# Attention products in 128x32 strips, with keys and weights spread into zeroed tiles, in a gated attention and feed-forward block

## The chip, the cores and the metric

The kernel runs on one core of one Trainium2 chip. The metric is the device time of one execution in microseconds (us); smaller is better. The profile names the engines: PE is TensorE (PEld its weight loads), DVE VectorE, ACT ScalarE, POOL GpSimd; SP issues most of the DMA transfers. All times are in us unless marked ns.

## The reference

The input x holds 1024 tokens (16 x 64) of 256 features; the context has the same shape. Attention runs *inside one token*, between its 16 heads: for each token the 16 query heads are scored against the 16 key heads of the same token.

```
ln(x)  = (x - mean) / sqrt(var + 1e-5)
Q = ln(x) Wq' + bq      K = ctx Wk' + bk      V = ctx Wv' + bv     (16 heads of 16)
weight[h, g] = softmax over g of ( Q[h] . K[g] )                   (16 x 16 per token)
attn[h]      = sum over g of weight[h, g] V[g]
x  = x + tanh(g_xattn) (attn Wo' + bo)
x  = x + tanh(g_ffn) bitlinear(relu(bitlinear(ln(x), w1)), w2)
```

`bitlinear` rounds each token's activations to 8 bits (scaled by the token's largest magnitude) and the weights to -1, 0 or 1 (scaled by the mean magnitude of the matrix). w1 is 1024 x 256, w2 256 x 1024. Everything up to the second layer norm is in float32.

## The kernel before, in words

The 1024 tokens are four groups (`i` or `m`, 0 to 3) of 256; a group is two halves of 128 tokens. Each engine has one list of calls, written out by hand at the end of its block (POOL L363 to L401, ACT L520 to L576, PE L695 to L774, DVE L939 to L1022). An engine works through its list in that order; semaphores (`wait_ge`, `then_inc`) tie the lists together. SP issues the loads in a fixed order (L223 to L251), then waits for each result and stores it. PSUM has eight banks, given out by lists such as `S_AT` and `P_AT` (L141 to L152), so a product also waits until its bank has been read out.

One group passes through these steps. PE makes keys, queries and values (`project`, L589: 128 tokens x 256 features, four products, eight records in the trace, since a float32 product shows as two). ACT copies them out of PSUM (`keys`, `queries`, `values`), POOL adds the biases (`key_bias`, `query_bias`, `value_bias`), and DVE transposes 32x32 blocks (`key_T`, `query_T`, `value_T`) into `k_t`, `q_t`, `v_t`. `first_stats` (DVE) and `first_rstd` (POOL) give the first layer norm.

`score(i)` (L622) then makes 32 products (64 records) of 32 rows x 128 columns. The array is used in four row parts `q`, each with its own 32 partitions of `q_t` and `k_t` and its own PSUM bank. A product's stationary operand holds four tokens, its moving operand 64 columns with the keys of the same four tokens. Of the 128 x 64 results only the blocks in which query token and key token are the same are used. So a group's scores fill four banks, and `scores` on ACT (L451) picks the used blocks in four copies of 32 partitions each, into `pr`.

```
for u in range(8):
    for q in range(4):
        part = slice(32 * q, 32 * q + 32)
        last = nc.tensor.matmul(ps[:, S_AT[i] + q, 64 * u:64 * u + 64], four_tokens(q_t[i % 3], part, u // 2, u % 2), ...
```

DVE subtracts the row maxima (`maxima`, `centred_scores`), ACT takes the exponent (`exponents`), DVE sums and inverts (`denominators`, `inverse`), POOL multiplies (`normalised`), and DVE transposes the weights into `p_t` (`weights_T`, L870). `weights_times_v(i)` (L633) has the same form as `score`: 64 records into four banks, and `weighted` on ACT (L465) picks the used blocks in four copies. DVE reorders them to tokens (`attention_rows`), PE transposes (`attention_T`), ACT copies (`aT`), PE multiplies with Wo (`outputs`), and DVE adds the residual (`second_residual`, into `x2`; POOL's `residual` has added the bias to it before) and takes the statistics (`second_stats`).

The feed-forward part follows: `second_rstd` (POOL), `centred` and `scaled` (ACT) and `token_maxima`, `token_scales` (DVE) round the tokens; PE transposes (`tokens_T`) and multiplies with w1 (`hidden`, per half); DVE takes the maximum of each token's 1024 hidden values (`hidden_scales`, L912); ACT scales and rounds (`hidden`, L506); PE transposes (`hidden_T`), ACT or DVE copies out, PE multiplies with w2 (`feed`) and DVE adds the result (`result`), which SP stores.

The two weight matrices are summed by ACT (`weight_sum`), PE adds the sums up (`weight_total`), DVE makes the scales (`weight_scales`, L815) and rounds both matrices (`round_weights`, L824, 128 x 2048 each), and ACT takes the signs (`ternary`), which `hidden` and `feed` need.

## Time and profile before

| | us |
|---|---|
| median of 3 runs | 88.26 (88.23 to 88.91) |
| the profiled execution, its own time | 88.58 |
| span in that profile | 86.6 |
| PE busy in the span | 75.5 |
| DVE busy in the span | 66.8 |
| ACT busy in the span | 62.5 |
| POOL busy in the span | 40.2 |

The span runs from the first to the last event of the program in the profile; the execution's own time has some more around it. Busy times are sums over stages that differ, so they say which engine does most and not which one sets the end. For that one reads the chain of work that ended last, and the busy times of stretches cut at the places where the chain changes its engine.

### The profile page before, as it was taken

The page shows a single profiled execution, that of the slowest core. Times are in us where ns is not written, and L with a number is a line of the kernel's source. Part 1 is how long each engine was busy: PE and PEld are TensorE (multiplying, and loading weights), DVE is VectorE, ACT ScalarE, POOL GpSimd, SP SyncE. Part 2 cuts the span into 40 slices and gives each one's busy share as a digit, 9 for nine tenths or more (in the row PEclk, how much of TensorE's full clock was granted, in tenths as well). Part 3 has the DMA queues.
Part 4 walks back from the last instruction along what each step waited for, and adds up shares of the span by engine and source line. Part 5 has one row for each costly group of instructions (what it writes and reads, how often), then busy time and mean ns, then how long its engine had stood idle before and what let it go on. Part 6 is the DMA issues. An engine that isn't in the chain of part 4 may idle for free.

```text
span 86.6 us, 2207 instructions
## 1 busy us (share of the span) xinstructions
PE 75.5 (87%) x848; PEld 59.0 (68%) x848; DVE 66.8 (77%) x137; ACT 62.5 (72%) x96; POOL 40.2 (46%) x84
## 2 busy tenths in 40 slices
PE   4999999999999999989967399987599599899950
PEld 1368887987988879978846187953376366578730
DVE  4441986858738997989689995599999999999760
ACT  0600205998599995999987997696999998998600
POOL 4009473574749825693930491386326836100000
PEclk9999999999999999999997556999999999999999
DMA  2978799999998000000000000000000001010414
GB/s 40 323 252 319 258 377 371 374 385 388 376 376 296 26 0 8 0 8 8 0 0 0 0 4 8 0 0 0 0 0 0 0 8 61 0 61 0 157 41 165
DMA packets 7305, 10.15 MB, mean 117 GB/s; under 512 B 768, under 2 KB 4480, under 8 KB 7296
## 3 DMA queue, kind: packets, MB, share of 16 engines
q1 hardware_dynamic: 6608, 9.51, 31.2%
q10 hardware_dynamic: 688, 0.53, 1.8%
q8 instruction: 6, 0.10, 0.5%
q14 instruction: 3, 0.02, 0.1%
HBM read 8.98 MB, written 1.05 MB: 116 GB/s over the span
## 4 chain that ended last, share of the span: by engine, by line
PE 56%; DVE 26%; ACT 6%; issue 5%; ACTq 2%; POOL 0%; DVEq 0%; POOLq 0%
PE ps L589 32%; DVE hmax L915 10%; PE ps L641 7%; PE ps L628 7%; PE ps L584 5%; ACT o_raw L472 5%; DVE x L887 4%; DVE st L893 3%; PE ps L691 2%; DVE hm L918 2%; ACTq L32 2%; DVE o_sb L932 2%; DVE am L900 2%; DVE hqT L926 1%; DVE top L905 1%
## 5 line engine op out<-in xcount | busy, mean ns | idle before, releaser
L589 PE MATMUL ps<-wo_sb,aT 128*128 128x256 f32 x32 | 9.7, 456 | 1.7 <-ACT aT L479 1.7
L472 ACT ACTIVATE o_raw<-ps 32x512 f32<-32x512 f32 x16 | 9.4, 586 | 1.8 <-PE ps L641 1.5
L458 ACT ACTIVATE pr<-ps 32x512 f32<-32x512 f32 x16 | 9.4, 588 | 1.4 <-PE ps L628 1.0
L510 ACT ACTIVATE hb<-ps,c,hf 128x1024 bf16<-128x1024 f32 x8 | 9.6, 1201 | 0.6 <-DVE hf L920 0.4
L915 DVE TENSOR_REDUCE hmax<-ps 128x1 f32<-128x1024 f32 x8 | 9.6, 1206 | 0.0
L691 PE MATMUL ps<-w_q,hqT 128*128 128x256 bf16 x64 | 8.0, 273 | 1.6 <-ACT hqT L517 0.9
L641 PEld LDWEIGHTS ps<-p_t,v_t 32*128 32x128 f32 x256 | 7.9, 191 | 2.0 <-DVE x L887 1.2
L641 PE MATMUL ps<-p_t,v_t 32*128 32x64 f32 x256 | 8.5, 279 | 0.9 <-DVE x L887 0.8
L589 PEld LDWEIGHTS ps<-wo_sb,aT 128*128 128x128 f32 x32 | 6.8, 225 | 3.3 <-ACT aT L479 2.2
L676 PE MATMUL ps<-w_q,xqT 128*128 128x512 bf16 x32 | 8.1, 379 | 1.0 <-DVE x L887 1.0
L628 PEld LDWEIGHTS ps<-k_t,q_t 32*128 32x128 f32 x256 | 7.9, 191 | 1.2 <-issue 1.2
L628 PE MATMUL ps<-k_t,q_t 32*128 32x64 f32 x256 | 8.6, 294 | 0.1
L589 PE MATMUL ps<-wv_sb,cv_sb 128*128 128x256 f32 x32 | 7.7, 385 | 0.3 <-ACT o_raw L472 0.3
L691 PEld LDWEIGHTS ps<-w_q,hqT 128*128 128x128 bf16 x64 | 5.9, 98 | 3.0 <-issue 1.1
L589 PE MATMUL ps<-wk_sb,ca_sb 128*128 128x256 f32 x32 | 7.8, 386 | 0.0
L589 PE MATMUL ps<-wq_c,xt_sb 128*128 128x256 f32 x32 | 7.6, 386 | 0.0
L326 POOL TENSOR_TENSOR pr<-pr,rden 128x512 f32<-128x512 f32 x4 | 4.2, 1057 | 6.4 <-DVE rden L868 6.4
L589 PEld LDWEIGHTS ps<-wk_sb,ca_sb 128*128 128x128 f32 x32 | 6.2, 198 | 1.2 <-issue 0.3
L589 PEld LDWEIGHTS ps<-wv_sb,cv_sb 128*128 128x128 f32 x32 | 5.9, 190 | 1.2 <-ACT o_raw L472 0.5
L317 POOL TENSOR_TENSOR v_pad<-v_raw,bv_sb 128x512 f32<-128x512 f32 x4 | 5.1, 1278 | 3.4 <-DMA bv_sb<-bv_dram 1.8
L589 PEld LDWEIGHTS ps<-wq_c,xt_sb 128*128 128x128 f32 x32 | 5.9, 190 | 0.9
L851 DVE STREAM_TRANSPOSE v_t<-v_pad 128x1024 f32<-128x1024 f32 x4 | 4.8, 1212 | 1.8 <-POOL v_pad L317 1.8
(94 smaller groups left out, 153.7 us busy)
## 6 DMA issues: line engine op xcount, KB each, us to landing
ca_sb<-ctxa_dram SPq DMA_DIRECT2D x4, 256.0 KB, 6.2
xa_sb<-xa_dram SPq DMA_DIRECT2D x4, 256.0 KB, 7.4
xt_sb<-xt_dram SPq DMA_DIRECT2D x4, 256.0 KB, 7.9
w_f<-w2T_dram SPq DMA_DIRECT2D x1, 1024.0 KB, 9.8
cv_sb<-ctxv_dram SPq DMA_DIRECT2D x4, 256.0 KB, 9.0
w_f<-w1T_dram SPq DMA_DIRECT2D x1, 1024.0 KB, 11.5
x<-xb_dram SPq DMA_DIRECT2D x4, 256.0 KB, 10.3
out_dram<-o_sb SPq DMA_DIRECT2D x8, 128.0 KB, 1.8
```

The lines of the kernel that those rows point to most:

```text
L317: nc.gpsimd.tensor_tensor(spread(v_pad[i % 2]), v_raw[i % 2][:].rearrange("p s (d g) -> p s d g", g=H), bv_sb[:].rearrange("p (d g) -> p d ...
L458: nc.scalar.activation(pr[i % 3][part].rearrange("p (q u) g -> p q u g", q=4), products[part, :, :, j, :], ACT.Copy).then_inc(s_ok, 1)
L472: nc.scalar.activation(o_raw[i % 2][part].rearrange("p h (j r) -> p h j r", j=4), products[part, :, :, :, u], ACT.Copy).then_inc(o_raw_ok, 1)
L510: nc.scalar.activation(hb[m % 2][:, half, :].rearrange("p (b n) -> p b n", b=2), ps_h[half][m], ACT.Identity, bias=c128[:], scale=hf[m][:, ...
L584: nc.tensor.matmul(ps[:, bank, :], ones_bf[:], ones_bf[:].unsqueeze(1).to_broadcast([P, 4, P]), start=True, stop=True)
L589: last = nc.tensor.matmul(rows2(bank)[:, s, :], tokens[:, k, s, :], w[:, k, :], start=(k == 0), stop=(k == KC - 1))
L628: last = nc.tensor.matmul(ps[:, S_AT[i] + q, 64 * u:64 * u + 64], four_tokens(q_t[i % 3], part, u // 2, u % 2), k_t[i % 3][part, :, 8 * (u ...
L641: last = nc.tensor.matmul(ps[:, P_AT[i] + j, 64 * n:64 * n + 64], four_tokens(v_t[i % 3], part, q, s), p_t[i % 2][part, 4 * q:4 * q + 4, 1 ...
L676: last = nc.tensor.matmul(ps_h[half][m][:, b, :], xqT[m % 2][:, k, half, :], w1_q[:, k, 512 * b:512 * b + 512], start=(k == 0), stop=(k == ...
L691: last = nc.tensor.matmul(ps_y[half][m], hqT[m % 2][:, half, k, :], w2_q[:, k, :], start=(k == 0), stop=(k == FC - 1))
L851: nc.vector.transpose(by_token(v_t[i % 3]), blocks(v_pad[i % 2])).then_inc(v_t_ok, 1)
L915: nc.vector.tensor_reduce(hmax[m][:, at], ps_h[half][m], AX.XY, ALU.max).then_inc(hmax_ok[half], 1)
```

## The change

The products change their form. A stationary operand is now one token: all 128 partitions of `q_t` (or `v_t`) by 32 columns. The moving operand is 128 partitions x 64 columns of a new tile `k_z` (or `p_z`), which is zero but for four blocks: partitions 32n to 32n + 31 hold, in part n, what `k_t` (or `p_t`) holds there. Each product writes 32 partitions of PSUM by 64 columns (`strip`), four strips lie side by side, and all 32 products of a group fill one bank with no unused blocks.

- `k_z` and `p_z` are cleared once by POOL (`clear_keys`, `clear_weights`; two of each, 128 x 2048). `p_z` lies where `xa_sb` and `ca_sb` were.
- Keys of groups 0 to 2 are spread into `k_z` by ACT, four copies of 32 x 512 for a group (`K_ACT`); keys of group 3 and the weights of all four groups are spread by four transfers each from SP, which stand in SP's list behind the last load (`P_ACT`).
- `scores` on ACT is gone: DVE's `maxima` and `centred_scores` read the bank itself. `weighted` is one copy of 128 x 512.
- `round_weights` moves from DVE to POOL.
- On ACT the key spreads stand behind `keys(1)`, `keys(2)` and `exponents(0)`; `exponents(3)` and `weighted(1)` come ahead of the first `ternary`. On SP the feed-forward matrix w2 is now the last load.
- The lists of all engines, the order of the loads, the bank lists and the waits are written anew; results go to `x2` in place of `o_sb`, and `hidden_T` of half 0 is copied out by ACT and that of half 1 by DVE, as before.

The core of the diff:

```diff
-        k_t = ring("k_t", [P, H, 32], 3)
+        k_t = ring("k_t", [P, 512], 2)
+        k_z = ring("k_z", [P, 4, 512], 2)
+        p_z = [early_xa, early_ca]
...
-        S_AT = [0, 0, 0, 4]
-        P_AT = [0, 4, 0, 0]
...
-        def four_tokens(tile, part, first, odd):
-
-            return tile[part, 256 * first + odd:256 * first + 256:2]
+        def one_token(tile, token):
+
+            first = 64 * (token // 2)
+            return tile[:, first + token % 2:first + 64:2]
+
+        def strip(bank, n, first):
+
+            return ps[32 * n:32 * n + 32, bank, first:first + 64]
...
+        K_ACT = [4, 4, 4, 0]
+        P_ACT = [0, 0, 0, 0]
...
+            def spread_keys(i):
+                sp.wait_ge(k_t_ok, i + 1)
+                if i < 2:
+                    sp.wait_ge(keys_cleared[i], 1)
+                else:
+                    sp.wait_ge(s_mm, i - 1)
+                for n in range(K_ACT[i], 4):
+                    part = slice(32 * n, 32 * n + 32)
+                    sp.dma_start(k_z[i % 2][part, n, :], k_t[i % 2][part, :]).then_inc(keys_spread[i], 16)
+
+            def spread_weights(i):
+                sp.wait_ge(p_t_ok, i + 1)
+                if i < 2:
+                    sp.wait_ge(weights_cleared[i], 1)
+                else:
+                    sp.wait_ge(pv_mm, i - 1)
+                for n in range(P_ACT[i], 4):
+                    part = slice(32 * n, 32 * n + 32)
+                    sp.dma_start(p_z[i % 2][part, n, :], p_t[i % 2][part, :]).then_inc(weights_spread[i], 16)
+
             def store(m, half):
                 sp.wait_ge(o_ok[half], m + 1)
-                sp.dma_start(out[m][:, half, :], o_sb[m][:, half, :]).then_inc(st_out[2 * m + half], 16)
+                sp.dma_start(out[m][:, half, :], x2[m][:, half, :]).then_inc(st_out[2 * m + half], 16)
...
+            sp.dma_start(w2_f[:], chunks(w2T)).then_inc(ld_w2, 16)
+            spread_weights(0)
+            spread_keys(3)
+            spread_weights(1)
+            spread_weights(2)
+            spread_weights(3)
+            store(0, 1)
...
+            def clear_keys(n):
+                nc.gpsimd.memset(k_z[n][:], 0.0).then_inc(keys_cleared[n], 1)
+
+            def clear_weights(n):
+                if n == 0:
+                    pool.wait_ge(st1_ok, 2 * NS)
+                else:
+                    pool.wait_ge(k_mm, NS)
+                nc.gpsimd.memset(p_z[n][:], 0.0).then_inc(weights_cleared[n], 1)
+
+            def round_weights(n, w, summed, rounded):
+                pool.wait_ge(wscaled, 2)
+                pool.wait_ge(summed, 1)
+                nc.gpsimd.tensor_scalar(w[:], w[:], wscale[:, n:n + 1], ROUND, ALU.mult, ALU.add).then_inc(rounded, 1)
...
+            clear_keys(0)
+            pads()
+            clear_keys(1)
             first_rstd(0)
-            pads()
+            key_bias(1)
             first_rstd(1)
-            key_bias(1)
+            first_rstd(2)
             query_bias(1)
-            first_rstd(2)
             key_bias(2)
+            clear_weights(0)
             query_bias(2)
+            clear_weights(1)
+            normalised(0)
+            key_bias(3)
+            value_bias(0)
             first_rstd(3)
-            value_bias(0)
+            normalised(1)
+            value_bias(1)
             query_bias(3)
-            normalised(0)
-            value_bias(1)
-            key_bias(3)
-            normalised(1)
             normalised(2)
+            residual(0)
             value_bias(2)
+            round_weights(0, w1_f, w1_abs_ok, w1_rounded)
+            round_weights(1, w2_f, w2_abs_ok, w2_rounded)
+            normalised(3)
             value_bias(3)
-            residual(0)
+            second_rstd(0)
             residual(1)
-            normalised(3)
-            second_rstd(0)
...
-            def scores(i):
-                act.wait_ge(s_mm, i + 1)
-                if i >= 3:
-                    act.wait_ge(p_t_ok, i - 2)
-                products = ps[:, S_AT[i]:S_AT[i] + 4, :].rearrange("p q (u j g) -> p q u j g", u=8, j=4)
-                for j in range(4):
-                    part = slice(32 * j, 32 * j + 32)
-                    nc.scalar.activation(pr[i % 3][part].rearrange("p (q u) g -> p q u g", q=4), products[part, :, :, j, :],
-                                         ACT.Copy).then_inc(s_ok, 1)
+            def spread_keys(i):
+                act.wait_ge(k_t_ok, i + 1)
+                if i < 2:
+                    act.wait_ge(keys_cleared[i], 1)
+                else:
+                    act.wait_ge(s_mm, i - 1)
+                for n in range(K_ACT[i]):
+                    part = slice(32 * n, 32 * n + 32)
+                    nc.scalar.activation(k_z[i % 2][part, n, :], k_t[i % 2][part, :], ACT.Copy).then_inc(k_z_ok, 1)
...
-                products = ps[:, P_AT[i]:P_AT[i] + 4, :].rearrange("p j (r u h) -> p h j r u", u=4, h=H)
-                for u in range(4):
-                    part = slice(32 * u, 32 * u + 32)
-                    nc.scalar.activation(o_raw[i % 2][part].rearrange("p h (j r) -> p h j r", j=4), products[part, :, :, :, u],
-                                         ACT.Copy).then_inc(o_raw_ok, 1)
+                nc.scalar.activation(o_raw[i % 2][:], ps[:, P_AT[i], :].rearrange("p (c h) -> p h c", h=H), ACT.Copy).then_inc(o_raw_ok, 1)
...
             def score(i):
                 pe.wait_ge(q_t_ok, i + 1)
-                pe.wait_ge(k_t_ok, i + 1)
-                for u in range(8):
-                    for q in range(4):
-                        part = slice(32 * q, 32 * q + 32)
-                        last = nc.tensor.matmul(ps[:, S_AT[i] + q, 64 * u:64 * u + 64], four_tokens(q_t[i % 3], part, u // 2, u % 2),
-                                                k_t[i % 3][part, :, 8 * (u // 2) + u % 2:8 * (u // 2) + 8:2].rearrange("p g j -> p j g"),
-                                                start=True, stop=True)
+                if K_ACT[i] > 0:
+                    pe.wait_ge(k_z_ok, sum(K_ACT[:i + 1]))
+                if K_ACT[i] < 4:
+                    pe.wait_ge(keys_spread[i], 16 * (4 - K_ACT[i]))
+                by_key = k_z[i % 2][:].rearrange("p q (b g t) -> p q b g t", g=H, t=2)
+                for w in range(8):
+                    for n in range(4):
+                        token = 4 * w + n
+                        last = nc.tensor.matmul(strip(S_AT[i], n, 64 * w), one_token(q_t[i % 3], token),
+                                                by_key[:, :, token // 2, :, token % 2], start=True, stop=True)
                 last.then_inc(s_mm, 1)
 
             def weights_times_v(i):
-                pe.wait_ge(p_t_ok, i + 1)
+                if P_ACT[i] > 0:
+                    pe.wait_ge(p_z_ok, sum(P_ACT[:i + 1]))
+                if P_ACT[i] < 4:
+                    pe.wait_ge(weights_spread[i], 16 * (4 - P_ACT[i]))
                 pe.wait_ge(v_t_ok, i + 1)
-                for q in range(4):
-                    for s in range(2):
-                        for j in range(4):
-                            part = slice(32 * j, 32 * j + 32)
-                            n = 2 * q + s
-                            last = nc.tensor.matmul(ps[:, P_AT[i] + j, 64 * n:64 * n + 64], four_tokens(v_t[i % 3], part, q, s),
-                                                    p_t[i % 2][part, 4 * q:4 * q + 4, 16 * s:16 * s + 16],
-                                                    start=True, stop=True)
+                for w in range(8):
+                    for n in range(4):
+                        token = 4 * w + n
+                        last = nc.tensor.matmul(strip(P_AT[i], n, 64 * w), one_token(v_t[i % 3], token),
+                                                p_z[i % 2][:, :, 16 * token:16 * token + 16], start=True, stop=True)
                 last.then_inc(pv_mm, 1)
...
-            pe.wait_ge(k_sb0_ok, 1)
             queries(1)
             keys(2)
             pe.wait_ge(q_raw_ok, 2)
-            pe.wait_ge(k_raw_ok, 1)
             score(0)
             queries(2)
+            keys(3)
+            score(1)
             values(0)
-            pe.wait_ge(s_ok, 4)
-            score(1)
+            score(2)
+            values(1)
             pe.wait_ge(v_raw_ok, 1)
             queries(3)
-            values(1)
-            pe.wait_ge(s_ok, 8)
-            score(2)
-            keys(3)
+            values(2)
             pe.wait_ge(v_raw_ok, 2)
+            values(3)
             weight_total()
-            values(2)
-            pe.wait_ge(s_ok, 12)
             weights_times_v(0)
-            pe.wait_ge(v_raw_ok, 3)
             score(3)
-            pe.wait_ge(o_raw_ok, 4)
-            values(3)
             attention_T(0)
-            pe.wait_ge(s_ok, 16)
+            pe.wait_ge(v_raw_ok, 4)
             weights_times_v(1)
+            pe.wait_ge(sc_ok, 4)
             outputs(0)
-            pe.wait_ge(x2_ok, 1)
             weights_times_v(2)
             attention_T(1)
+            attention_T(2)
             outputs(1)
-            attention_T(2)
+            outputs(2)
+            tokens_T(0)
             weights_times_v(3)
-            tokens_T(0)
-            pe.wait_ge(x2_ok, 2)
-            outputs(2)
             pe.wait_ge(x2_ok, 3)
             hidden(0, 0)
+            attention_T(3)
             hidden(0, 1)
-            attention_T(3)
+            outputs(3)
             tokens_T(1)
-            outputs(3)
...
-                if i >= 3:
-                    dve.wait_ge(s_mm, i - 2)
-                nc.vector.transpose(k_t[i % 3][:], k_sb[i % 2][:].rearrange("p g s d -> p g (s d)")).then_inc(k_t_ok, 1)
+                if i >= 2 and K_ACT[i - 2] > 0:
+                    dve.wait_ge(k_z_ok, sum(K_ACT[:i - 1]))
+                if i >= 2 and K_ACT[i - 2] < 4:
+                    dve.wait_ge(keys_spread[i - 2], 16 * (4 - K_ACT[i - 2]))
+                nc.vector.transpose(k_t[i % 2][:].rearrange("p (b g t) -> p g b t", g=H, t=2),
+                                    k_sb[i % 2][:].rearrange("p g s d -> p g (s d)")).then_inc(k_t_ok, 1)
...
+            def scores_of(i):
+                return ps[:, S_AT[i], :].rearrange("p (n g) -> p n g", g=H)
+
             def maxima(i):
-                dve.wait_ge(s_ok, 4 * (i + 1))
-                nc.vector.tensor_reduce(mx[i][:], pr[i % 3][:], AX.X, ALU.max).then_inc(mx_ok, 1)
+                dve.wait_ge(s_mm, i + 1)
+                nc.vector.tensor_reduce(mx[i][:], scores_of(i), AX.X, ALU.max).then_inc(mx_ok, 1)
 
             def centred_scores(i):
                 dve.wait_ge(mx_ok, i + 1)
-                nc.vector.tensor_tensor(pr[i % 3][:], pr[i % 3][:], mx[i][:].unsqueeze(2).to_broadcast([P, 32, H]),
+                if i >= 3:
+                    dve.wait_ge(p_t_ok, i - 2)
+                nc.vector.tensor_tensor(pr[i % 3][:], scores_of(i), mx[i][:].unsqueeze(2).to_broadcast([P, 32, H]),
                                         ALU.subtract).then_inc(sc_ok, 1)
...
             first_stats(0)
             centre_weights()
+            first_keys()
             first_stats(1)
-            first_keys()
             key_T(0)
+            first_stats(2)
             first_queries()
             query_T(0)
             key_T(1)
-            first_stats(2)
+            first_stats(3)
             query_T(1)
-            first_stats(3)
             maxima(0)
+            key_T(2)
             centred_scores(0)
-            key_T(2)
-            query_T(2)
+            gated_bias()
             denominators(0)
             inverse(0)
+            query_T(2)
+            maxima(1)
+            centred_scores(1)
+            weights_T(0)
+            maxima(2)
+            denominators(1)
+            centred_scores(2)
+            inverse(1)
+            key_T(3)
             value_T(0)
-            maxima(1)
+            denominators(2)
+            inverse(2)
+            weights_T(1)
+            value_T(1)
             query_T(3)
-            weights_T(0)
-            centred_scores(1)
+            weights_T(2)
             weight_scales()
-            maxima(2)
-            centred_scores(2)
-            denominators(1)
-            key_T(3)
-            denominators(2)
-            inverse(1)
-            inverse(2)
-            value_T(1)
             attention_rows(0)
-            weights_T(1)
-            gated_bias()
-            round_weights(0, w1_f, w1_abs_ok, w1_rounded)
+            maxima(3)
+            centred_scores(3)
             value_T(2)
-            maxima(3)
-            weights_T(2)
+            denominators(3)
+            inverse(3)
+            attention_rows(1)
             second_residual(0)
-            centred_scores(3)
             second_stats(0)
-            denominators(3)
-            attention_rows(1)
-            round_weights(1, w2_f, w2_abs_ok, w2_rounded)
-            inverse(3)
+            attention_rows(2)
+            weights_T(3)
             value_T(3)
-            weights_T(3)
-            attention_rows(2)
             token_maxima(0)
             token_scales(0)
             second_residual(1)
             second_stats(1)
-            token_maxima(1)
```

## Rows read from the trace of the kernel before

**Rows 1.** The page, busy us, share of the span, instructions, by engine.
```profile
PE 75.5 (87%) x848; PEld 59.0 (68%) x848; DVE 66.8 (77%) x137; ACT 62.5 (72%) x96; POOL 40.2 (46%) x84
```
**Rows 2.** Busy time by stretch: length, engines (instructions), clock, DMA share, GB/s.
```profile
13.76:41.74 27.98, 27.56 (x454) 23.90 (x452) 22.05 (x40) 24.30 (x41) 17.24 (x17) 1.00 0.54 193
41.74:53.59 11.85, 8.96 (x86) 7.04 (x87) 9.46 (x20) 10.61 (x18) 5.66 (x7) 0.71 0.01 2
53.59:83.96 30.37, 26.39 (x264) 19.05 (x262) 27.45 (x64) 24.99 (x35) 11.46 (x38) 1.00 0.07 22
83.96:86.60 2.64, 0.00 (x0) 0.00 (x0) 0.00 (x0) 0.00 (x0) 0.00 (x0) 1.00 0.45 149
```
**Rows 3.** The chain in order of time: start us, us, what.
```profile
15.18 2.08 PE ps L628 x64
17.25 3.65 PE ps L589 x16
...
30.63 0.12 PE ps L602 x2
...
39.16 0.44 PE ps L652 x4
...
39.62 2.11 PE ps L641 x64
41.74 1.94 PE ps L589 x8
...
44.50 2.16 PE ps L641 x64
...
46.68 0.59 ACT o_raw L472
...
49.78 3.78 PE ps L589 x8
...
53.59 0.76 DVE x L887
```
**Rows 4.** Groups by line and form, PE: count, busy us, mean ns, idle before.
```profile
L628 PE MATMUL ps<-k_t,q_t 32*128 32x64 f32 x256 | 8.6, 294 | 0.1
```
**Rows 5.** Groups by line and form, ACT.
```profile
L458 ACT ACTIVATE pr<-ps 32x512 f32<-32x512 f32 x16 | 9.4, 588 | 1.4 <-PE ps L628 1.0
L472 ACT ACTIVATE o_raw<-ps 32x512 f32<-32x512 f32 x16 | 9.4, 586 | 1.8 <-PE ps L641 1.5
...
L487 ACT ACTIVATE u<-x,mv 128x256 f32<-128x256 f32 x8 | 3.6, 500 | 1.6 <-DVE mv L896 1.6
...
L479 ACT ACTIVATE aT<-ps 128x512 f32<-128x512 f32 x4 | 2.4, 596 | 0.3 <-PE ps L652 0.2
```
**Rows 6.** Transfers of the page: rate by slice; count, KB of one, us to landing.
```profile
GB/s 40 323 252 319 258 377 371 374 385 388 376 376 296 26 0 8 0 8 8 0 0 0 0 4 8 0 0 0 0 0 0 0 8 61 0 61 0 157 41 165
...
ca_sb<-ctxa_dram SPq DMA_DIRECT2D x4, 256.0 KB, 6.2
...
out_dram<-o_sb SPq DMA_DIRECT2D x8, 128.0 KB, 1.8
```
**Rows 7.** Timeline of SP, one issue: start us, us, operation.
```profile
21.20 0.43 SPq L251 DMA_DIRECT2D cv_sb<-ctxv_dram  x1
```
**Rows 8.** Groups by line and form, POOL and DVE.
```profile
L915 DVE TENSOR_REDUCE hmax<-ps 128x1 f32<-128x1024 f32 x8 | 9.6, 1206 | 0.0
...
L326 POOL TENSOR_TENSOR pr<-pr,rden 128x512 f32<-128x512 f32 x4 | 4.2, 1057 | 6.4 <-DVE rden L868 6.4
...
L880 DVE STREAM_TRANSPOSE o_tm<-o_raw 128x512 f32<-128x512 f32 x4 | 2.8, 690 | 0.5 <-ACT o_raw L472 0.5
...
L855 DVE TENSOR_REDUCE mx<-pr 128x32 f32<-128x512 f32 x4 | 2.6, 660 | 1.1 <-ACT pr L458 1.1
...
L827 DVE TENSOR_SCALAR w_f<-w_f,wscale 128x2048 f32<-128x2048 f32 x2 | 2.5, 1258 | 0.0
...
L275 POOL MEMSET q_pad<- 128x1056 f32 x1 | 1.0, 977 | 0.0
```

277 lines of the change are left out of this document (153 added, 124 removed).

## The prediction

> **What bounds the kernel now.** I read the busy times first. TensorE (PE) is busy for 75.5 of 86.6 us, VectorE (DVE) 66.8, ScalarE (ACT) 62.5, GpSimd (POOL) 40.2 [rows 1]. None of these says what bounds the kernel, since the stages differ; the table by stretch does [rows 2]. From 13.76 to 41.74 us PE is busy for 27.56 of 27.98 us: projections and attention products are bound by PE. From 41.74 to 53.59 us no engine is full, and the granted clock is 0.71. From 53.59 to 83.96 us DVE is busy for 27.45 of 30.37 us and the chain runs through DVE almost piece by piece, so the feed-forward stage is bound by DVE. The last 2.64 us hold only the last store.
>
> The chain in order of time [rows 3] shows what the middle stretch waits for. `weights_times_v(1)` ends at 39.62 + 2.11 = 41.73; `outputs(0)` takes 1.94; PE then waits for x2 of group 0; `weights_times_v(2)` runs from 44.50 to 46.66; ACT copies its four banks out in four pieces (first at 46.68, 0.59 each); and `outputs(1)` starts at 49.78 and takes 3.78 us instead of 1.94. That is the lower of PE's two clock levels, 1.2 instead of 2.4 GHz, after a PE that was less busy. So x2 of group 1, with which DVE's closed stretch begins, comes at 53.59.
>
> The profiled execution took 88.58 us, of which the span is 86.60 and 1.98 lie around it. The median is 88.26, 0.32 below the profiled one.
>
> **The change, part by part.** T is the time of one group of 64 product records (32 products).
>
> *Products.* Before, 64 records of a 32x128 tile take 2.08 us [rows 3], 32.5 ns per record. The number of records stays 64, and each still streams 64 columns, but through all 128 rows and 32 columns of the array, and all results go to one bank. The trace has no instruction of this shape. Bound from above: no overlap among the four strips. A projection streams 16 records of 256 columns in 3.65 us [rows 3], 228 ns each, so 64 columns take 57 ns, and T = 64 x 57 = 3.65 us. Bound from below: four strips fully at once, T = 16 x 57 = 0.9 us. I take 2.08: the nearest row is the same count of weight loads and products, also in four independent quarters of the array. One record there lasts 294 ns on average and one starts every 32.5 ns [rows 4], so they do overlap.
>
> What no run here shows, the Trainium skill states in "TensorE: Matmul & The Clock Gate", Part 3 (Packing small matmuls): strips in different column groups run at once, three of them 2.38 times as fast as in sequence. By that T would be about 3.65 / 2.38 = 1.5 us (an estimate from that page). The sum does not use it.
>
> *ACT.* The 16 score copies of 588 ns and 16 copies of weighted values of 586 ns go [rows 5], 18.8 us. Added are 4 copies of 128x512, 0.6 us each by the `aT` row [rows 5], and 12 key spreads of 32x512, at most 0.6 each: 9.6 us. Lower bound for a spread: half of that, as an ACT copy of 128x256 from SBUF is 0.5 [rows 5]. Net about 9 us less ACT. Most of it lies beside a busy PE and earns nothing; what earns is one 0.6 us copy in place of four (2.4 us) between `weights_times_v(2)` and `outputs(1)`.
>
> *Order up to 41 us.* Score 0 starts at 15.18 now. In the new order `first_stats(2)` stands ahead of `first_queries` on DVE, which delays query_T(0) to about 15.3; the key spread (four copies from 11.4) is done at 13.6. From there PE's list to the end of `weights_times_v(1)` is six groups of products (12.5), seven projections of 1.83 (12.8), one transposition (0.44) and the weight total (0.12) [rows 3]: 25.9, so 41.2 instead of 41.73. Removed waits (score copies) earn nothing here, as PE had other work: its idle time in this stretch is 0.4 us [rows 2]. The closest supplies by my sums: q_t of group 3 at 35.4 for score(3) at 36.6; transferred weights of groups 1 and 2 at 36.8 and 40.4 for 39.2 and 43.0. A DMA of 64 KB costs SP 0.43 us to issue and, by the 128 KB store, 1.8 us to land [rows 6, 7]; so four of them are in about 3.6 us after p_t. Weights 0 queue behind the last load (the rates of the first 13 slices of 2.165 us sum to 9.0 MB, in by 28 us [rows 6]) and land at about 30, for 34.5.
>
> *POOL.* Four clearings of 128x2048 at the memset's rate (977 ns for 1056, so 1.9 us) lie between 1.5 and 23 us; normalised(0) moves to 24.3 behind them, still 6 us ahead of its use, and POOL's biases keep ahead of PE. Rounding, 1.26 us each on DVE [rows 8], is not in the trace for POOL. Bounds for 128x2048: 1.9 us (memset, no input) and 4 x 1.06 = 4.2 us (two inputs) [rows 8]; I take 3.0, as it has one input. Queued behind both on POOL are normalised(3), value_bias(3) and second_rstd(0), and behind normalised(3) weights_T(3). Rounding starts when weight_scales is done, 36.6; normalised(3) is due at 45.3, since DVE comes to weights_T(3) at 46.4. So up to 4.3 us each is hidden, and the 2.5 us that DVE loses are free before 46. DVE's maxima read PSUM instead of SBUF; a reduction of 1024 from PSUM is 1.21 us and one of 512 from SBUF 0.66 [rows 8], so nothing is counted.
>
> *41 to 54 us.* `outputs(0)` ends at 43.0, `weights_times_v(2)` at 45.1 (the wait for x2 is gone), ACT's one copy at 45.7, attention_rows(2) on DVE (0.69 [rows 8]) at 46.4, both transpositions at 46.9, `outputs(1)` at 48.7 at full clock. DVE comes to second_residual(1) behind weights_T(3), value_T(3) and the token scales of group 0, at 49.5. That is 4.1 us ahead of 53.59. If the clock falls again, `outputs(1)` costs 1.8 us more, of which 0.8 are covered.
>
> *After.* No DVE operation of the feed-forward stage is removed or added; hidden_scales stay 8 x 1.21 us and small steps [rows 8]. Group 3 must keep up: p_t at 47.1, four transfers landed by 50.8, `weights_times_v(3)` 51.3 to 53.4, attention_rows(3) at 54. That fits DVE's order (token_maxima(1) ends at 53.8). So DVE takes the same 30.4 us: 79.9, plus 2.6 for the store, 82.5, plus 1.98, 84.5 against 88.58. On the median's level 84.2; I add 0.2 because seven of the eight results now come within 4 us, and SP issues their stores one by one. Forecast: **84.4 us**.
>
> **Rivals.**
> *Strips don't overlap (the other side).* The strips read the moving data of all 128 partitions each, where the old ones read 32 each; the trace has nothing that does this four times at once. If they run one behind another, T = 3.65. Seven groups lie ahead of second_residual(1), 7 x 1.57 = 11.0 us later, less 0.9 of DVE work that is done meanwhile: about 59.6 instead of 49.5, and 94.5 us. It turns to a loss at T = 2.08 + 4.1 / 7 = 2.67. Half overlap, T = 3.0, gives 90.6. For it: no row shows the shape. Against it: rows of four quarters overlap.
>
> *A late transfer takes the place of the removed copies.* Between weights_T and the product stands a DMA now, and for group 3 there is no PE work to fill. Its room is 51.3 - 47.1 = 4.2 us from p_t to landed. The loads of the context took 6.2 us to land (behind others, on a full queue) [rows 6]; with 1.3 for the first three issues that makes 7.5, and attention_rows(3) and everything behind it on DVE come 3.3 us later, 84.4 + 3.3 = 87.7 us, no change. For it: four transfers of 32 partitions each, issued in turn. Against it: no other traffic at that time, and 1.8 us for twice the bytes.
>
> *Faster than forecast.* T near 1.3 would take 5 us off PE's list, but DVE's own list to 36.6 has only 2 to 3 us of waits to give; 82 us.
>
> **How the numbers follow.** The forecast with its cover (82.5 to 87) has 0.60, non-overlap 0.21 (90 to 95), the late transfer 0.15 (87 to 89.5), faster than that 0.04. The likeliest case's own range is 82.5 to 87; the whole range, 81.8 to 91.5, takes in the half overlap and leaves out about 0.17 above and 0.03 below. One per cent of 88.26 is 0.9, about what a measurement can tell from no change. Faster by over 1% (below 87.4): 0.66, from the forecast, the faster case and a little of the late transfer; within: 0.10; slower: 0.24.
>
> **What would show it.** Right: the group of 64 product records takes 2.2 us or less in the chain; `weights_times_v(1)` ends near 41 us; x2 of group 1 starts near 49.5; the last DVE result ends near 80; no wait on a weights transfer above 1 us except for group 3. Wrong: records spaced by 57 ns (non-overlap), PE waiting for transferred weights, normalised(3) after 46.4 with rounding above 4.3 us each, or `outputs(1)` again at 3.8 us.

## The result and the profile after

| | us |
|---|---|
| after, executions at a granted clock of 1.0 | 78.45, 78.45, 78.80 |
| after, median of 4 runs | 80.84 (78.45 to 83.15) |
| before, beside them | 88.39 (88.23 to 88.91) |
| ratio after / before | 0.888, interval 0.8825 to 0.8935 |
| forecast | 84.4 (81.8 to 91.5) |

In some executions PE's mean granted clock was about 0.975 instead of 1.0 and they took up to 5 us longer; the comparisons leave those out, but all three profiles of the kernel after (the one here: 82.89 us, span 80.2) are of such executions, so they give durations, and a place in time or a wait need not be that of the executions compared.

The change makes the kernel faster, as forecast, but by 9.9 us instead of 4, below the range. The group of 64 product records is the first thing to look for. The timeline of PE, kernel after: start us, us, operation, count, and in brackets the idle time before it.

```profile
14.58 1.14 PE L707 MATMUL ps<-k_z,q_t 128*32 128x64 f32 x64
15.65 1.99 PE L664 MATMUL ps<-wq_c,early_xt 128*128 128x256 f32 x8
...
32.77 1.10 PE L720 MATMUL ps<-early_xa,v_t 128*32 128x64 f32 x64
33.70 1.15 PE L707 MATMUL ps<-k_z,q_t 128*32 128x64 f32 x64
38.10 0.63 PE L730 MATMUL ps<-ident,o_tm 128*128 128x128 f32 x4 [3.26 <-DVE o_tm L965]
```

The first group starts at 14.58 and the next projection at 15.65: T (the time of one group) = 1.07 us, where the forecast has 2.08. (`early_xa` and `early_ca` are the memory of `p_z`.) A record starts every 16.7 ns instead of 32.5 [rows 3]. The last line is new: PE stands still for 3.26 us for the transposed values of group 0 (and from 38.70 to 42.11 its granted clock is at the lower level, 0.5). What PE lost, DVE shows. Busy time by stretch, kernel after; columns as in [rows 2], whose first two stretches these are, and then that from x2 of group 1 to the last result.

```profile
13.76:41.74 27.98, 22.80 (x454) 19.13 (x453) 27.50 (x40) 19.17 (x34) 22.89 (x19) 0.95 0.69 230
41.74:53.59 11.85, 9.30 (x166) 7.19 (x165) 10.22 (x25) 9.39 (x15) 8.77 (x17) 0.98 0.10 25
49.29:77.95 28.66, 23.54 (x252) 16.45 (x253) 26.40 (x65) 23.46 (x32) 11.26 (x37) 1.00 0.09 31
```

In the first stretch PE falls from 27.56 to 22.80 us and DVE rises from 22.05 to 27.50: the projections and products are no longer bound by PE, and DVE has almost no free time left there. Three DVE instructions are 5.3 us longer than before. The timeline of DVE, kernel after, and below it the same three in the kernel before.

```profile
18.97 3.17 DVE L888 TENSOR_SCALAR tbo<-bo_sb,tg 128x256 f32<-128x256 f32 x1
...
34.38 1.02 DVE L896 TENSOR_SCALAR w<-wmean 128x2 f32<-128x2 f32 x1
35.32 2.03 DVE L897 TENSOR_SCALAR wgate<-wmean,tg 128x2 f32<-128x2 f32 x1
37.26 0.70 DVE L965 STREAM_TRANSPOSE o_tm<-o_raw 128x512 f32<-128x512 f32 x1
```
```profile
31.06 0.15 DVE L821 TENSOR_SCALAR w<-wmean 128x2 f32<-128x2 f32 x1
31.12 0.22 DVE L822 TENSOR_SCALAR wgate<-wmean,tg 128x2 f32<-128x2 f32 x1
...
38.37 0.59 DVE L813 TENSOR_SCALAR tbo<-bo_sb,tg 128x256 f32<-128x256 f32 x1
```

Same operations, same sizes, 6.22 us instead of 0.96. Beside each of them POOL is at work. The timeline of POOL, kernel after:

```profile
18.95 1.30 POOL L350 TENSOR_TENSOR q_pad<-q_raw,bq_sb 128x512 f32<-128x512 f32 x1
20.20 1.79 POOL L378 MEMSET early_ca<- 128x2048 f32 x1
...
34.06 1.32 POOL L364 TENSOR_TENSOR v_pad<-v_raw,bv_sb 128x512 f32<-128x512 f32 x1
35.32 3.96 POOL L383 TENSOR_SCALAR w_f<-w_f,wscale 128x2048 f32<-128x2048 f32 x2
```

`tbo` begins with the query bias and ends 0.15 us after the memset behind it (20.20 + 1.79 = 21.99 against 18.97 + 3.17 = 22.14); `w` ends with the value bias (35.40 against 35.38); `wgate` lasts as long as the first rounding (35.32 to 37.35). So a small DVE instruction stands behind a long POOL one. The Trainium skill states this in "SBUF — State Buffer", SBUF: two separate sides: DVE and GpSimd share a port pair, an exclusive lock held for a whole instruction. The trace agrees with the blocking, and `tbo` outlasts two POOL instructions.

Which of the two begins first decides it. Above, `tbo` begins 0.02 us behind the query bias. In the run with the rounding on DVE (below) it begins 0.07 us ahead of it and takes 0.34 us; the timelines of DVE and of POOL there:

```profile
18.80 0.34 DVE L881 TENSOR_SCALAR tbo<-bo_sb,tg 128x256 f32<-128x256 f32 x1
```
```profile
18.87 1.43 POOL L350 TENSOR_TENSOR q_pad<-q_raw,bq_sb 128x512 f32<-128x512 f32 x1
```

So the 5.3 us are of this execution. In the second profile of the kernel after (the first run of the next section) `tbo` takes 3.16 us, `w` 0.15 and `wgate` 1.35, and PE waits 1.08 us instead of 3.26 for the transposed values. How much of it stands in the executions compared is not shown.

The other durations of the change, groups by line, kernel after (answering to [rows 4], [rows 5] and [rows 8]), and then the transfers of the weights:

```profile
L527 ACT ACTIVATE k_z<-k_t 32x512 f32<-32x512 f32 x12 | 7.5, 626 | 1.2 <-DVE k_t L922 1.0
...
L707 PE MATMUL ps<-k_z,q_t 128*32 128x64 f32 x256 | 4.6, 222 | 1.9 <-DVE q_t L911 1.9
L707 PEld LDWEIGHTS ps<-k_z,q_t 128*32 128x32 f32 x256 | 3.9, 109 | 3.0 <-DVE q_t L911 2.3
```
```profile
early_xa<-p_t SPq DMA_DIRECT2D x8, 64.0 KB, 2.6
early_ca<-p_t SPq DMA_DIRECT2D x8, 64.0 KB, 2.0
```

### The profile page after: what moved, and what is told of

The parts are those of the page before. It is cut to its first block, busy times and chain, and to the rows that moved or that the text cites. A ratio compares the mean times of both kernels' runs of the same rounds, so it can differ in the third digit from the quotient of the medians.

```text
span 80.2 us, 2221 instructions
## 1 busy us (share of the span) xinstructions
PE 65.6 (82%) x845; PEld 50.3 (63%) x848; DVE 68.3 (85%) x135; ACT 53.3 (67%) x80; POOL 50.2 (63%) x90
## 4 chain that ended last, share of the span: by engine, by line
DVE 49%; PE 13%; issue 13%; ACT 10%; DMA 8%; SPq 3%; POOL 2%; POOLq 0%; ACTq 0%
DMA early_xa<-xa_dram 8%; DVE hmax L1000 6%; DVE tbo L888 4%; DVE st L978 4%; DVE x L972 4%; PE ps L664 3%; PE ps L769 3%; DVE p_t L959 3%; ACT early_xt L586 3%; ACT hqT L593 3%; DVE wgate L897 3%; ACT k_z L527 3%; PE ps L720 2%; DVE v_t L929 2%; PE ps L761 2%
## 5 line engine op out<-in xcount | busy, mean ns | idle before, releaser
L586 ACT ACTIVATE early_xt<-ps,c,hf 128x1024 bf16<-128x1024 f32 x8 | 9.6, 1202 | 0.7 <-DVE hf L1005 0.6
L527 ACT ACTIVATE k_z<-k_t 32x512 f32<-32x512 f32 x12 | 7.5, 626 | 1.2 <-DVE k_t L922 1.0
L664 PE MATMUL ps<-wk_sb,early_ca 128*128 128x256 f32 x32 | 7.6, 379 | 0.0
L664 PE MATMUL ps<-wq_c,early_xt 128*128 128x256 f32 x32 | 7.5, 382 | 0.0
L664 PEld LDWEIGHTS ps<-wk_sb,early_ca 128*128 128x128 f32 x32 | 6.1, 190 | 0.9
L664 PEld LDWEIGHTS ps<-wq_c,early_xt 128*128 128x128 f32 x32 | 6.0, 190 | 0.9
L754 PEld LDWEIGHTS ps<-w_q,xqT 128*128 128x128 bf16 x32 | 2.7, 97 | 5.6 <-DVE hqT L1011 1.8
L707 PE MATMUL ps<-k_z,q_t 128*32 128x64 f32 x256 | 4.6, 222 | 1.9 <-DVE q_t L911 1.9
L707 PEld LDWEIGHTS ps<-k_z,q_t 128*32 128x32 f32 x256 | 3.9, 109 | 3.0 <-DVE q_t L911 2.3
L337 POOL TENSOR_TENSOR k_sb<-k_raw,bk_sb 128x512 f32<-128x512 f32 x3 | 3.8, 1280 | 2.3 <-ACT k_raw L511 2.3
```

The costliest lines, as they stand in the source:

```text
L337: nc.gpsimd.tensor_tensor(k_sb[i % 2][:].rearrange("p g s d -> p s g d"), k_raw[i % 2][:].rearrange("p s (g d) -> p s g d", g=H), bk_sb[:] ...
L527: nc.scalar.activation(k_z[i % 2][part, n, :], k_t[i % 2][part, :], ACT.Copy).then_inc(k_z_ok, 1)
L586: nc.scalar.activation(hb[m % 2][:, half, :].rearrange("p (b n) -> p b n", b=2), ps_h[half][m], ACT.Identity, bias=c128[:], scale=hf[m][:, ...
L664: last = nc.tensor.matmul(rows2(bank)[:, s, :], tokens[:, k, s, :], w[:, k, :], start=(k == 0), stop=(k == KC - 1))
L707: last = nc.tensor.matmul(strip(S_AT[i], n, 64 * w), one_token(q_t[i % 3], token), by_key[:, :, token // 2, :, token % 2], start=True, sto ...
L754: last = nc.tensor.matmul(ps_h[half][m][:, b, :], xqT[m % 2][:, k, half, :], w1_q[:, k, 512 * b:512 * b + 512], start=(k == 0), stop=(k == ...
```

## The experiments

Ratios are to the kernel before on the same chip.

**The kernel after again** (unchanged, on two more chips).

> The changed kernel unchanged, for a profile beside the other runs. Theory A (the product groups take 1.07 us instead of 2.08, so DVE sets the pace from 17 us on): about 78.5 us, x2 of group 1 at or before 49.3 us, PE idle for 3 us while DVE's two small scale instructions stand behind POOL's rounding. Theory B (what helps is the ACT work and the waits that are gone, the length of the products matters little): the same time. This run tells nothing apart, it is the level for the others.

> The kernel after, unchanged, beside the run before it on the same chip: 78.4 to 79.4 us where PE's granted clock stays at 1.0 and 80 to 83 where it is 0.975. The version with the other order of loads should be 1 us or more faster than this one, run for run at the same clock; if the two are level, the three waits that it removes were worth nothing.

Measured, at a granted clock of 1.0: 78.42 and 79.39 us, ratio 0.887 (0.877 to 0.897); on the other chip 78.16 and 79.06, ratio 0.879 (0.866 to 0.893). The result repeats. In the first run's profile x2 of group 1 comes at 47.38, as expected, but PE waits 1.08 us and not 3. The version with the other order of loads ("Weights 0 ahead of x2") was not faster but over 1 us slower.

**Is T the reason? Products in sequence.** The order of the products alone changes, in `score` as shown and in `weights_times_v` alike: eight in a row in one strip, instead of the four strips in turn.

```
-                for w in range(8):
-                    for n in range(4):
+                for n in range(4):
+                    for w in range(8):
```

> The same 32 products per group in another order: eight in a row go to the same strip of 32 columns, then the next strip. If overlap of the four strips makes T short, T rises to about 64 x 57 ns = 3.65 us or more, and the time to 90 to 94 us. If the short weight loads (32 columns instead of 128) alone make it short, T stays near 1.07 us and the time near 78.5 us.

Measured: 90.68 us, ratio 1.020 (1.012 to 1.027). The chain in order of time:

```profile
14.54 3.20 PE ps L707 x64
```

T is 3.20 us, 50 ns a record, against 1.07 and 16.7: in turn the group is 3.0 times as fast, and without that the change is a loss of 2%. This is nearly the rival "Strips don't overlap" of the prediction, which put T at 3.65. Inside one strip a record does start every 57 ns (starts of single records in the trace), as that rival has it; the rest of the 0.45 us is overlap where one strip follows another.

**Half and half.** In each group 16 products go round the strips and 16 in sequence, to see how the time follows T.

```
-                for w in range(8):
-                    for n in range(4):
+                for w, n in [(w, n) for w in range(4) for n in range(4)] + [(w, n) for n in range(4) for w in range(4, 8)]:
```

> The changed kernel with the first 16 products of each group going round the four strips and the last 16 one strip after the other, so T is about (1.07 + 3.2) / 2 = 2.1 us, the value of the forecast, with no instruction added. Theory A (the forecast failed in the size of T alone): 84.4 us within 1. Theory B (ACT copies and waits were worth more than the forecast gave them, T is secondary): 80 to 82 us. By the line between 78.4 us at 1.07 and 90.5 at 3.2: 84.3 us.

Measured: 82.7 us, ratio 0.929 (0.919 to 0.940). The timeline of PE and of DVE (x2 of group 1, in `second_residual(1)`):

```profile
15.70 1.94 PE L706 MATMUL ps<-k_z,q_t 128*32 128x64 f32 x64
17.56 1.99 PE L664 MATMUL ps<-wq_c,early_xt 128*128 128x256 f32 x8
...
47.97 0.75 DVE L970 SCALAR_TENSOR_TENSOR x<-ps,tg,x 128x512 f32<-128x512 f32 x1
```

T = 17.56 - 15.70 = 1.86 us. So T = 1.07, 1.86 and 3.20 give 78.45, 82.7 and 90.7 us: 5.4 us per us of T in the lower part and 6.0 in the upper. At the forecast's T of 2.08 the line between the last two is at 84.0; the forecast was 84.4. The three were measured on different chips; by their ratios (0.888, 0.929, 1.020) the line is at 0.944, which is 83.3 us beside the 88.26 of the forecast. With its own T the forecast's sum comes out to about 1 us; the size that failed is T. `tbo` took 0.33 us and `wgate` 0.23 in the half-and-half run, so the waits of DVE behind POOL have little part in it.

**The products twice.** Each group of 64 records is issued twice.

> Every group of 32 products is issued twice, with the same result, so T is about 2.1 us as the forecast had it. Six more groups before the end of weights_times_v(1) are 6.4 us. Theory A: PE had some 4 to 5 us of idle time before 45 us, so the loss is 2 to 4 us, 80.5 to 82.5 us. Theory B: no change, 78.5 within 0.5 us. If the size of T were the whole miss of the forecast: 84.4 us.

Measured: 92.89 us, ratio 1.039 (1.029 to 1.050). This tells nothing of T. The timeline of PE:

```profile
14.43 2.14 PE L708 MATMUL ps<-k_z,q_t 128*32 128x64 f32 x128
...
24.54 0.43 PE L708 MATMUL ps<-k_z,q_t 128*32 128x64 f32 x14
27.38 2.81 PE L708 MATMUL ps<-k_z,q_t 128*32 128x64 f32 x114 [2.41 <-issue]
```

The first group of 128 records takes 2.07 us, twice 1.03. But inside later groups PE waits for no engine and no transfer of data, 2.41 us in the last line and 6.9 in the whole ("issue" on the product lines: 4.3 and 2.6). The kernel has 1024 instructions more here, and it looks as if their supply came late. The page counts 10 packets on the instruction queue in the span, 16 KB each, where the kernel after has 6, and the four waits above 1 us in the product groups each end 1.2 to 1.5 us behind the end of such a packet (packets until 25.90, 39.68, 43.45 and 47.38, records again at 27.38, 40.90, 44.73 and 48.92). No run took it apart. Doubling work by more instructions was the wrong probe, and the half-and-half order, which adds none, replaced it.

**What holds the rest? DVE unblocked.** `tbo` is made by ACT; `wgate` goes ahead of `wscale`, and POOL's rounding waits for both.

```
-                nc.vector.tensor_scalar(tbo[:], bo_sb[:], tg[:, 0:1], None, ALU.mult).then_inc(tbo_ok, 1)
+                nc.scalar.activation(tbo[:], bo_sb[:], ACT.Copy, scale=tg[:, 0:1]).then_inc(tbo_ok, 1)
...
-                pool.wait_ge(wscaled, 2)
+                pool.wait_ge(wscaled, 4)
```

> tbo (a DVE instruction of 3.17 us in the changed kernel, 0.59 before) is made on ACT, and the two small scale instructions (1.02 and 2.03 us, 0.15 and 0.22 before) run before the rounding is released. Theory A with the block of DVE by POOL on the path: 2 to 4 us less, 74.5 to 76.5 us, PE's idle time at 35 us falls from 3.3 us to about 1. If these stalls are covered by other waits: 78.5 us.

Measured: 79.0 us (77.93 to 79.26), ratio 0.884 (0.875 to 0.893): no gain. DVE's busy time falls from 66.6 us or more to 63.8, and the long `tbo` and `wgate` are gone (`w`, beside the value bias, still takes 1.22), but another wait stands in their place. The timelines of ACT and of PE:

```profile
31.12 1.91 ACT L492 ACTIVATE w_q<-w_f 128x2048 bf16<-128x2048 f32 x1 [2.01 <-DMA w_f<-w2T_dram]
```
```profile
33.27 0.35 PE L683 MATMUL ps<-wabs,ones 128*128 128x2 f32 x2 [1.76 <-ACT w_q L492]
```

The sum of w2 waits for w2, the last load, which lands at 31.1 us, and PE's weight total behind it waits 1.76 us. Whether this wait ate a gain, or the executions compared had little of the block to lose, is not shown.

**w2 loaded earlier.** The same, and the load of w2 goes ahead of the four of x2, which now all come last.

```
+            sp.dma_start(w2_f[:], chunks(w2T)).then_inc(ld_w2, 16)
             sp.dma_start(ident[:], eye).then_inc(ld_eye, 16)
             sp.dma_start(x2[0][:], xb[0]).then_inc(ld_xb[0], 16)
...
-            sp.dma_start(w2_f[:], chunks(w2T)).then_inc(ld_w2, 16)
```

> The run without the two blocks of DVE by POOL (e4), and the load of w2 ahead of the four loads of x2. In e4 PE waited 1.8 us for the sum of w2, which landed last, at 31.1 us; here it should land at about 28.5 us. If that wait ate what the removed blocks gave: 1.5 to 2.5 us less than e4, 76 to 77 us. If DVE's list was the bound anyway: 78 us as e4.

Measured: 78.38 us (77.29 to 78.73), ratio 0.871 (0.855 to 0.888), the lowest of all, but its interval overlaps that of the kernel after. The wait moved on again, to the transfer of weights 0 behind the loads. The timeline of PE and of DVE (x2 of group 1):

```profile
32.41 1.10 PE L726 MATMUL ps<-early_xa,v_t 128*32 128x64 f32 x64 [0.89 <-DMA early_xa<-p_t]
...
45.15 0.75 DVE L973 SCALAR_TENSOR_TENSOR x<-ps,tg,x 128x512 f32<-128x512 f32 x1
```

And the busy time up to there, columns as in [rows 2]:

```profile
13.76:45.15 31.39, 28.04 (x544) 23.23 (x543) 28.94 (x51) 25.14 (x40) 28.78 (x26) 1.00 0.66 214
```

With `tbo` and the long `wgate` gone DVE is still busy for 28.94 of 31.39 us. So its own list fills this stretch almost alone: without any wait of DVE, x2 of group 1 could come 2.4 us earlier at most.

**Weights 0 ahead of x2.** On top of the two changes before, the call `spread_weights(0)` on SP moves ahead of the four loads of x2 too.

> The kernel with tbo on ACT, wgate ahead of wscale and the load of w2 ahead of those of x2, and now the four transfers of weights 0 are issued ahead of the four loads of x2 too, so that they queue behind 1 MB less. In the run without this PE waited 0.9 us for that transfer, landed at 32.4 us. Theory: it lands near 30 us, the wait goes, and the rest of it is worth 0.5 to 0.9 us: 77.3 to 78.0 us, ratio to the kernel before 0.86 to 0.87. Rival: the wait of PE moves to something else in the same place (the values or the weight total), and the time stays within 0.3 us of the last, 78.1 to 78.7 us.

Measured: 79.86 and 80.33 us at clock 1.0, against 78.16 and 79.06 of the kernel after beside it; its ratio is 0.899 (0.888 to 0.910). Neither theory: slower than either end. The timelines of SP and of PE:

```profile
24.20 3.27 SPq L254 DMA_DIRECT2D early_xa<-p_t  x4
...
29.64 2.42 SPq L244 DMA_DIRECT2D k_z<-k_t  x4
32.16 3.10 SPq L254 DMA_DIRECT2D early_ca<-p_t  x4
35.36 2.44 SPq L254 DMA_DIRECT2D early_xa<-p_t  x4
```
```profile
34.50 1.17 PE L713 MATMUL ps<-k_z,q_t 128*32 128x64 f32 x64 [0.92 <-DMA k_z<-k_t]
...
40.91 1.10 PE L726 MATMUL ps<-early_xa,v_t 128*32 128x64 f32 x64 [1.09 <-DMA early_xa<-p_t]
```

The wait for weights 0 is gone. But SP now waits for `p_t` with the loads of x2 behind it, and from 24.20 on it issues 20 transfers without a pause, some 0.6 us each, until 37.80. Keys 3 and weights 2, later in its list, are late by 0.92 and 1.09 us. So in this run the list of SP, not a transfer by itself, is what is full.

**Rounding on DVE.** The kernel after with both roundings put back on DVE, behind `centred_scores(3)` and `attention_rows(1)`.

> The changed kernel with both roundings back on DVE (1.26 us each), behind centred_scores(3) and attention_rows(1). DVE gets 2.5 us more and loses the blocks by the rounding (1.3 to 3 us). If moving the rounding to POOL was worth its 2.5 us of DVE: 80 to 81 us. If the blocks ate it: 78.5 within 0.7 us.

Measured: 82.7 us, ratio 0.928 (0.918 to 0.939), above both expectations. The timelines of DVE and of PE:

```profile
37.49 1.28 DVE L900 TENSOR_SCALAR w_f<-w_f,wscale 128x2048 f32<-128x2048 f32 x1
...
41.37 1.79 DVE L900 TENSOR_SCALAR w_f<-w_f,wscale 128x2048 f32<-128x2048 f32 x1
43.09 0.74 DVE L970 SCALAR_TENSOR_TENSOR x<-ps,tg,x 128x512 f32<-128x512 f32 x1
```
```profile
45.54 0.98 PE L723 MATMUL ps<-ident,o_tm 128*128 128x128 f32 x4 [3.38 <-DVE o_tm L963]
46.31 3.94 PE L657 MATMUL ps<-wo_sb,aT 128*128 128x256 f32 x11
```

The two roundings take 3.1 us of DVE right where it has no free time, x2 of group 0 and the transposed values come later (x2 at 43.09; in the run unblocked, 40.12), and PE, idle for 3.38 us, goes on at a granted clock of 0.64 from 45.50 to 50.30. So of the 9.9 us that the change gains, about 4 hang on the rounding having left DVE, this fall of the clock included.

**Why was the row form a poor model for the strips?** Four variants of the kernel before, one run each, since the times of groups decide. Before, a record of the scores loads 128 columns of weights, and the records take the four quarters of the rows in turn.

Only 32 columns of weights (three quarters of the scores are left out; here and in the next one the products of `keep_warm` are also spread over four banks, not shown):

```
-                        last = nc.tensor.matmul(ps[:, S_AT[i] + q, 64 * u:64 * u + 64], four_tokens(q_t[i % 3], part, u // 2, u % 2),
+                        last = nc.tensor.matmul(ps[0:32, S_AT[i] + q, 64 * u:64 * u + 64], four_tokens(q_t[i % 3], part, u // 2, u % 2)[:, 0:32],
```

> The kernel before, with a stationary operand of 32 columns instead of 128 in the score products (one token of four, three quarters of the scores are left out); the weighted values keep 128 columns. If the weight loads of 128 columns set the 2.08 us, a group of scores falls to 1.1 to 1.4 us while a group of weighted values stays at 2.08. If the number of instructions or the stream of 64 columns sets it, both stay at 2.08.

The same, and each quarter of the rows in its own 32 columns:

```
-                        last = nc.tensor.matmul(ps[0:32, S_AT[i] + q, 64 * u:64 * u + 64], four_tokens(q_t[i % 3], part, u // 2, u % 2)[:, 0:32],
+                        last = nc.tensor.matmul(ps[part, S_AT[i] + q, 64 * u:64 * u + 64], four_tokens(q_t[i % 3], part, u // 2, u % 2)[:, 0:32],
```

> The kernel before with score products of 32 x 32 tiles, as in the run with 32 columns (three quarters of the scores are left out), but now each quarter of the rows multiplies into its own 32 columns of the array, where in that run all four used the first 32. So far: 32 rows x 128 columns take 32.5 ns a record in turn, 32 x 32 in the same columns 29.4, and 128 moving columns 58 ns, so that the streaming sets the row form's pace; four strips with columns of their own take 16.7. Theory: records that share columns of the array get through at most two at a time, whichever rows they use, and records with columns of their own three to four at a time; then the score group falls from 1.9 to 1.0 - 1.3 us here. Rival: what the strips gain comes from their 128 rows or their one bank, not from their own columns: the group stays at 1.8 - 2.0 us. Time of the kernel within 1 us of 88.5 by the rival, by the theory up to 3 us less (three of four score groups stand on the path).

The products of one quarter in sequence (in `weights_times_v` alike):

```
-                for u in range(8):
-                    for q in range(4):
+                for q in range(4):
+                    for u in range(8):
```

> The kernel before; the same 64 records per group, but the products of one quarter of the rows follow one another before the next quarter begins (before, the scores took the four quarters in turn). Question: how much did the quarters overlap in the old form, 2.08 us a group? Theory: they overlapped, but less than the strips do; in sequence a record then takes about the 50 ns of the strips in sequence, the group 3.2 us, and the overlap of the old form is 3.2 / 2.08 = 1.5-fold beside the 3.0-fold of the strips. Rival: the quarters never overlapped and a record of the old form simply takes 32.5 ns: the group stays at 2.0 to 2.2 us. Time of the kernel: 88 to 90 us by the rival, 7 groups of 1.1 us more, 94 to 97 us, by the theory.

128 moving columns:

```
-                        last = nc.tensor.matmul(ps[:, S_AT[i] + q, 64 * u:64 * u + 64], four_tokens(q_t[i % 3], part, u // 2, u % 2),
-                                                k_t[i % 3][part, :, 8 * (u // 2) + u % 2:8 * (u // 2) + 8:2].rearrange("p g j -> p j g"),
+                        last = nc.tensor.matmul(ps[:, S_AT[i] + q, 64 * min(u, 6):64 * min(u, 6) + 128], four_tokens(q_t[i % 3], part, u // 2, u % 2),
+                                                k_t[i % 3][part, :, 8 * (u // 2):8 * (u // 2) + 8].rearrange("p g j -> p j g"),
```

> The kernel before, with 128 moving columns instead of 64 in each record of the scores (the scores are not the reference's; the weighted groups are left as they were). If the 32.5 ns between two records are set by the streaming of 64 columns, the score group goes from 1.9 - 2.1 to over 3 us; if they are set by the start of a record (its weight load or its issue) and the streaming lies beside the other quarters, it stays below 2.4 us. My theory is the second, since loading 32 instead of 128 columns of weights moved the group by only 0.2 us, which leaves the issue of a record. Time of the kernel 88 to 90 us by the second, 91 to 94 by the first.

Measured, the chain in order of time, one score group each: with 32 columns, with 32 columns of its own, with 128 moving columns.

```profile
15.10 1.88 PE ps L628 x64
```
```profile
15.64 1.88 PE ps L628 x64
```
```profile
15.21 3.71 PE ps L628 x64
```

Narrow weights save 0.2 us of the 1.0, columns of their own nothing more (kernels 88.49 and 89.65 us beside 88.55 to 92.13 and 88.23 to 92.41 of the kernel before). The rival held there: sharing columns isn't the limit. Doubled moving columns raise the group from 2.08 to 3.71 (95.54 us), so the streaming sets the pace, against my expectation. In sequence the kernel takes 156.39 us. Busy time by stretch, two of its score groups:

```profile
15.06:24.00 8.94, 8.94 (x66) 8.82 (x65) 3.01 (x9) 2.36 (x3) 2.73 (x4) 0.68 1.06 383
29.93:37.14 7.21, 7.21 (x66) 7.09 (x65) 3.38 (x4) 1.12 (x2) 2.16 (x4) 0.88 0.00 0
```

At full clock these are 8.94 x 0.68 = 6.1 and 7.21 x 0.88 = 6.3 us, 95 to 99 ns a record. The row form in turn takes 32.5, about a third, just as the strips do (50 / 16.7 = 3.0).

These averages hide something that the starts of single records in the traces show. Inside one quarter a record starts every 118 ns at clock 1.0, in turn as in sequence. Inside one strip it is 57 to 62 ns in turn and 56 to 59 in sequence. In turn, four records start within some 20 ns, one in each quarter or strip, and the next four follow after that time. So both forms overlap almost four-fold; the average of the sequence is lower than 118 or 57 only because records overlap at each change of quarter or strip.

What differs is the record inside its own part: 118 ns with 32 rows and 128 columns, 57 to 62 with 128 rows and 32 columns, for the same 64 moving columns. Weights of 32 columns, in the same or in their own columns, make it 110 ns, so their width is not the reason. With 128 moving columns it is 220: 64 columns more cost 102 ns where those of a projection cost 57, so streaming through 32 rows is about half as fast. Why stays open. Beside the rows, the banks differ (four against one), and no run here takes that apart.

## Why the prediction was wrong in size

*Products, T.* This is the step that failed: "I take 2.08: the nearest row is the same count of weight loads and products". T is 1.07. Both bounds were sound: inside one strip a record starts every 57 to 62 ns, as the 57 of the projections had it, and the lower bound of 0.9, four strips fully at once, is nearly what happens. The row form was the wrong neighbour: its records overlap four-fold too, but inside one quarter they start only every 118 ns. No row of before shows this, though the starts in its trace do; with the 57 ns of a projection's 64 columns, 32.5 ns a record looked like an overlap of 1.75, and the strips were given the same. The estimate of 1.5 us by the Trainium skill, "TensorE: Matmul & The Clock Gate", Part 3 (three strips 2.38 times as fast), was nearer than the value taken; the runs have 3.0 times for four strips, 3.20 against 1.07 us.

*Order up to 41 us, and x2 of group 1 at 49.5.* In sum right at its own T: between the half-and-half run (47.97 at T = 1.86) and the sequence (55.91 at 3.20) the line is at 49.3 for 2.08. With T = 1.07 PE's list gets 7 x 1.01 = 7.1 us shorter, which would make 42.4. The executions at clock 1.0 have it near 45.5 (spans of 76.2 to 76.7, less the 30.9 that all three profiles of the kernel after show from there to the end). In the profile above it is 80.2 - 49.3:

```profile
49.29 0.75 DVE L972 SCALAR_TENSOR_TENSOR x<-ps,tg,x 128x512 f32<-128x512 f32 x1
```

So 4.0 us came and 3.1 did not. By then DVE paces this stretch and not PE: in the run with w2 earlier only 2.4 us of its time up to there are free. The profiles show new waits there: DVE behind POOL, the load of w2, the weights behind the loads. Removing the first alone gave nothing and the first two at most a little, as another wait then stood in its place; what each costs in the executions compared is not shown. `outputs(1)` ran at full clock, as forecast (3.62 us for it and `outputs(2)` together).

*The rival "faster".* It said that DVE "has only 2 to 3 us of waits to give; 82 us". Its place was right, its price wrong: [rows 2] show DVE busy for 22.05 of 27.98 us, 5.9 us of waits.

*After.* The "same 30.4 us" of DVE were 28.66. In the half-and-half run they are 29.97 (47.97 to 77.94) and in the sequence 30.36, so most of this goes with T too; that it comes through the products of group 3 is not shown. The store took 2.3 instead of 2.6. From the forecast's 84.5: 4.0 for x2 of group 1, 1.7 here and 0.3 for the store leave 78.5.

*POOL.* "I take 3.0" for a rounding: 1.98 each; 1.9 for a clearing: 1.79. normalised(3) ran at 41.52 in the profile after, against a due time of 45.3, so the rounding is hidden as forecast. "[T]he 2.5 us that DVE loses are free before 46" was wrong with this T: in that stretch DVE is the bound, and putting them back costs about 4 us. Not in the prediction at all was what POOL's new work does to DVE's small instructions, 5.3 us in the profile after.

*ACT.* Spreads cost 626 ns where at most 600 were taken; one copy in place of four between `weights_times_v(2)` and `outputs(1)` held.

*Late transfer.* Right that it doesn't decide for group 3: in the profile after its four issues end at 46.36 + 2.41 = 48.77, the product starts at 50.95 behind a transposition, without a wait for them. A transfer of 64 KB landed in 2.0 to 2.6 us where 1.8 was taken, and SP took 0.60 us or more for each issue (2.41 us for four) where 0.43 was taken. For groups 0 and 2 it became a wait of about 1 us once other waits were gone.

## What to carry to other kernels

When records overlap, the pace of a group is no duration: look at the starts of its records first (here 118 ns inside a quarter, 57 to 62 inside a strip) before a row of one shape is lent to another. A bound worked out from the nearest *single* record was better here than the group that looked most alike. And when one engine's list gets shorter by 7 us, read the busy time of the next engine in that stretch, not a guess of its waits: it tells where the gain stops.

## What the runs showed of the hardware that was not expected

- Four strips of 128 rows x 32 columns in turn: a record of 64 columns every 16.7 ns, 50 ns in sequence. Four quarters of 32 rows x 128 columns: 32.5 in turn, 95 to 99 in sequence at full clock. Inside one strip a record starts every 57 to 62 ns and inside one quarter every 118, in either order.
- PE's granted clock fell although PE was busy without a gap. In the row form in sequence it went from 1.00 (2.4 GHz) to 0.50 (1.2 GHz) inside the first score group, as the busy time by stretch shows (us, PE busy, clock):

```profile
16.50:18.00 1.50, 1.50 (x20) 1.00 1.07 380
18.00:20.00 2.00, 2.00 (x17) 0.59 1.06 391
20.00:22.00 2.00, 2.00 (x15) 0.50 1.02 384
```

- A DVE instruction of 2 values per partition took 2.03 us beside a POOL instruction of 1.98, and one of 256 values 3.17 us beside two when it began 0.02 us behind the first, but 0.34 us when it began 0.07 us ahead of it.
- With 1024 more PE instructions PE stood still for 6.9 us in the product groups while no engine and no transfer of data held it; the four longest of these waits each ended 1.2 to 1.5 us behind a 16 KB packet of the instruction queue.
